# An embedding tower on eight cores: one of the one-hots made by ScalarE, a sixth table split, and dense work moved

## The chip, the cores and the metric

The kernel runs on all 8 cores of one Trainium2 chip. Each core takes 256 of the 2048 samples and does the same program on them; there is no exchange between cores. The metric is the time of one execution on the device in microseconds, that of the slowest core.

## What is computed

26 tables are looked up by index, giving 26 vectors of 128 numbers for each sample. With the dense features (128 numbers) as a 27th vector, all pairwise dot products are taken, and dense features, products and dense features again go through three layers. Cut to the core:

```python
e = jnp.stack([tbl_0[ids[:, 0]], ..., tbl_25[ids[:, 25]]], axis=1)        # (2048, 26, 128)
sd = jnp.einsum('bfd,bd->bf', e, dense)
ss = jnp.einsum('bfd,bgd->bfg', e, e)
iu, ju = jnp.triu_indices(26, k=1)
z = jnp.concatenate([dense, sd, ss[:, iu, ju]], axis=1)
h = jnp.concatenate([z, dense], axis=1)                                    # 607 columns
h = jnp.maximum(h @ W_top1 + b_top1, 0.0)                                  # 512
h = jnp.maximum(h @ W_top2 + b_top2, 0.0)                                  # 256
y = h @ W_top3
```

## The kernel before

**Tiles.** A core's 256 samples are two tiles of 128 (`U = 2`, index u). The vectors are needed with the 128 numbers on the partitions; they are collected in `slots`.

**Picks.** The 13 smallest tables (1000 or 1250 rows; index i, 0 to 12) are loaded whole, in seven transfers (`TABLE_LOADS`; the last three hold tables 4 and 5, tables 6 to 8, and tables 9 to 12), and looked up by matmul: VectorE makes a one-hot (`make_onehot`, L608) by comparing the sample's index, spread over the partitions in PSUM by `spread`, with the row number; TensorE multiplies the table by it in 8 or 10 chunks. A table in `SPLIT` is first parted: ScalarE rounds a high part (`split_hi`, L517), VectorE subtracts for the low part (`split_lo`, L616), and TensorE does two fast matmuls for each chunk (L385, L387). A table not in `SPLIT`, 6 among them, is multiplied unrounded (L378). Five one-hot buffers and four pairs of parts go round.

**Turns.** The 13 other tables are gathered by index by GpSimd, one indirect transfer for each table and tile, 26 in all (L343), in the order of tile and table. Between gathers GpSimd does something (`between_gathers`): it fills a scratch area of 448 columns as a pause (L335), or, at the gathers in `DENSE_WEIGHTS`, adds one third of the two dense parts of the first weights (L326), for which it waits for the weights' transfer `first_sb`. TensorE turns the gathered rows in groups of four, four, four and one (`("turn", u, g)`, L369).

**Order.** `FILLS` lists picks and turns in the order in which TensorE does them: picks 0 to 3, turn 0.0, picks 4 and 5, turn 0.1, picks 6 and 7, turn 0.2, pick 8, turn 0.3, pick 9, turn 1.0, picks 10 and 11, turn 1.1, pick 12; behind these, turns 1.2 and 1.3. Each fills one of three PSUM banks in turn and waits until the fill three places before it has been copied into `slots` by ScalarE (`copy_fill`, L528 to L540). ScalarE works through the same list in order; ahead of the copy of pick i it makes the high parts of all split tables below i + `SPLIT_AHEAD` (4). VectorE has a list of its own, one-hots and low parts by turns, written out by hand. Every engine works strictly in order of its list.

**Products and layers.** `layer1_dense(u)` is the dense part of layer 1: an opening matmul that clears the bank (L418) and four blocks (L421). Tile 1's stands ahead of pick 11, tile 0's ahead of pick 12. Then TensorE does `pair_products(0, 0)`, turn 1.2, `pair_products(0, 1)`, turn 1.3, `pair_products(1, 0)` (L398), `single_products(1)` (L410) and the layers (L434, L443, L452). `pair_products(0, 0)` waits for the copy of pick 12, `pair_products(1, 0)` for that of turn 1.3.

Of the kernel before, what the change touches and what calls it, by code (L numbers as in the profile page):

```python
# [34 lines left out]
HALVES = 2  # L35
BANK = 512
NOH = 13
SPLIT = (2, 4, 5, 7, 8, 9, 10, 11, 12)
NCH, NCH_BIG = 8, 10
BIG = 1  # L40
OH_BUFS = 5
# [7 lines left out]
MOVES_BEFORE_PAIRS = 2  # L49
SPREAD_LATE = 1  # L50
X_SETS = (1, 2)
DENSE_WEIGHTS = (17, 18, 19)
PACED = 26
PAUSE = 448
SEL_BY_POOL = 4
TB = 3
HALVES_FROM = 18
# [71 lines left out]
def build_dlrm_tower(nc, dense_t, ids, ids_picked, tables, table_rows, packed, w_first, w_rest, widths, out):  # L129
# [31 lines left out]
    with ExitStack() as ctx:  # L161
# [11 lines left out]
        row_of = sb("row_of", [P, NCH_BIG], I32)  # L173
        idx = sb("idx", [P, U, F], I32)
        ids_rows = sb("ids_rows", [NOH, B], I32)
        ids_r = sb("ids_r", [NOH, B], F32R)
        sel = sb("sel", [NOH, NOH, P], F32R)
        onehot = [sb(f"onehot{i}", [P, NCH_BIG if i == BIG else NCH, B], F32R) for i in range(OH_BUFS)]
# [58 lines left out]
        x_set = sem("x_set")  # L237
        w_dense_made = sem("w_dense_made")
        dense_slot_made = sem("dense_slot_made")
        onehot_made = sem("onehot_made")  # L240
        hi_made = sem("hi_made")
        lo_made = sem("lo_made")
# [22 lines left out]

        def table(i):
            return tbl_raw[:, slice(*table_chunks(i)), :]

        def table_loaded(i):
            return next(tbl_landed[k] for k, (lo, hi) in enumerate(TABLE_LOADS) if lo <= i < hi), 16  # L270
# [87 lines left out]
        def _(pe):  # L358
            def fill(n):

                if n >= TB:
                    pe.wait_ge(bank_copied, n - TB + 1)
                bank = fill_bank(n)
                if FILLS[n][0] == "turn":
                    _, u, g = FILLS[n]
                    lo, hi = GROUPS[g]
                    pe.wait_ge(rows_landed[u][g], (hi - lo) * 16)
                    for j in range(lo, hi):
                        mm = nc.tensor.transpose(bank[:, (j - lo) * P:(j - lo + 1) * P], rows[u][:, j, :], ident[:])  # L369
                    mm.then_inc(turned, 1)  # L370
                    return
                i = FILLS[n][1]
                pe.wait_ge(onehot_made, i + 1)
                if i not in SPLIT:
                    pe.wait_ge(*table_loaded(i))
                    chunks = table(i).shape[1]
                    for c in range(chunks):
                        mm = nc.tensor.matmul(bank[:, 0:B], table(i)[:, c, :],  # L378
                                              onehot[i % OH_BUFS][:, c, :].bitcast(F32),
                                              start=c == 0, stop=c == chunks - 1)  # L380
                else:
                    pe.wait_ge(lo_made, SPLIT.index(i) + 1)
                    high, low = tbl_hi[SPLIT.index(i) % PARTS], tbl_lo[SPLIT.index(i) % PARTS]
                    for c in range(NCH):
                        nc.tensor.matmul(bank[:, 0:B], high[:, c, :], onehot[i % OH_BUFS][:, c, :],  # L385
                                         start=c == 0, stop=False)
                        mm = nc.tensor.matmul(bank[:, 0:B], low[:, c, :], onehot[i % OH_BUFS][:, c, :],  # L387
                                              start=False, stop=c == NCH - 1)
                mm.then_inc(picked, 1)
# [22 lines left out]
                                              tile_position=(0, q * QUAD))  # L412
                mm.then_inc(gram_made, 1)

            def layer1_dense(u):

                pe.wait_ge(w_dense_made, len(DENSE_WEIGHTS))
                nc.tensor.matmul(l1_out[u][:], sel[0:1, 1, :], sel[0:1, 0:N1, :].rearrange("p k n -> p (k n)"),  # L418
                                 start=True, stop=False)
                for k in range(N1):  # L420
                    nc.tensor.matmul(l1_out[u][:, k * P:(k + 1) * P], w_dense_sb[:, 0, k * P:(k + 1) * P],  # L421
                                     dense[:, u * P:(u + 1) * P], start=False, stop=False)

# [51 lines left out]
            warm(WARM_AFTER, P)  # L475
            pe.wait_ge(ident_made, 1)
            for n in range(EARLY_FILLS):
                if FILLS[n] in (("pick", NOH - 2), ("pick", NOH - 1)):
                    layer1_dense(1 if FILLS[n] == ("pick", NOH - 2) else 0)
                fill(n)  # L480
                if FILLS[n] == ("pick", SPREAD_LATE):
                    pe.wait_ge(onehot_made, -(-(NOH - SPREADS) // 2) * 2)
                    for i in range(SPREADS, NOH):
                        spread(i)
            pe.wait_ge(bank_copied, TILE_0_FILLS)
            pe.wait_ge(dense_slot_made, 1)
            middle, last = range(EARLY_FILLS, len(FILLS))
# [1 line left out]
            fill(middle)  # L489
            pair_products(0, 1)  # L490
            fill(last)
            pe.wait_ge(bank_copied, len(FILLS))
            pair_products(1, 0)
            single_products(1)
# [10 lines left out]
        def _(act):  # L505
            act.dma_start(ids_rows[:], ids_picked).then_inc(ids_rows_landed, 16)
            act.wait_ge(ident_made, 1)
            nc.scalar.copy(sel[:, SEL_BY_POOL:], ident[0:NOH, SEL_BY_POOL:NOH].unsqueeze(2).to_broadcast(
                [NOH, NOH - SEL_BY_POOL, P])).then_inc(sel_rest_made, 1)

            def split_hi(i):

# [51 lines left out]
            def relu2(u):  # L564

                for b in range(N2):
                    act.wait_ge(l2_made, N2 * u + b + 1)
                    nc.scalar.activation(h2[:, u, b * P:(b + 1) * P], l2_out[u][b], ACT.Relu,
                                         bias=b2_sb[:, b:b + 1]).then_inc(h2_made, 1)

            act.wait_ge(dense_landed, 16)
            nc.scalar.copy(slots[:, :, :, 0].rearrange("d u (g n h) -> d (u g) n h", h=2, n=QUAD),  # L572
                           dense[:].rearrange("d (g h n) -> d g n h", h=2, n=QUAD)).then_inc(dense_slot_made, 1)
            ahead = list(SPLIT)
            for n in range(EARLY_FILLS):
                if FILLS[n][0] == "pick":
                    while ahead and ahead[0] < FILLS[n][1] + SPLIT_AHEAD:
                        split_hi(ahead.pop(0))
                copy_fill(n)
            act.wait_ge(x_set, U)  # L580
            act.wait_ge(first_landed, 16)
            act.wait_ge(paused, pauses_before(PACED))
# [18 lines left out]
        def _(dve):  # L601
# [61 lines left out]
            make_onehot(6)  # L663
            split_lo(4)
            split_lo(5)
            for i in range(7, NOH):
                make_onehot(i)
                if i in SPLIT:
                    split_lo(i)
            dve.wait_ge(first_landed, 16)  # L670
            dve.wait_ge(x_set, U)
            choose_from_pairs(0, 0)
# [82 lines left out]
```

## Time and profile before

| | |
|---|---|
| timed runs, us | 75.15, 76.57, 77.95 (median 76.57) |
| profiled execution, us | 74.82 |
| spans of the cores in it, us | 71.1 to 73.1 |
| granted clock of TensorE | 1.0 on all cores |
| TensorE matmul busy, slowest core | 63.9 us of 73.1 |
| VectorE busy | 49.0 us |
| ScalarE busy | 32.7 us |
| GpSimd busy | 42.7 us |

The span runs from the first to the last instruction of a core; the execution's own time is a little longer. Busy shares are averages over stages that have different limits: up to about 47 us the picks keep TensorE and VectorE busy side by side while the loads run, from there on products and layers follow each other. "[1.57 <-DMA ...]" in a row is idle time of the engine just before the instruction, and what ended it.

### The profile page before, as it was taken

The page shows a single profiled execution, that of the slowest core. Times are in us where ns is not written, and L with a number is a line of the kernel's source. Part 1 is how long each engine was busy: PE and PEld are TensorE (multiplying, and loading weights), DVE is VectorE, ACT ScalarE, POOL GpSimd, SP SyncE. Part 2 cuts the span into 40 slices and gives each one's busy share as a digit, 9 for nine tenths or more (in the row PEclk, how much of TensorE's full clock was granted, in tenths as well). Part 3 has the DMA queues.
Part 4 walks back from the last instruction along what each step waited for, and adds up shares of the span by engine and source line. Part 5 has one row for each costly group of instructions (what it writes and reads, how often), then busy time and mean ns, then how long its engine had stood idle before and what let it go on. Part 6 is the DMA issues. An engine that isn't in the chain of part 4 may idle for free.

```text
span 73.1 us, 1708 instructions; the slowest of 8 cores (71.1 to 73.1 us)
## 1 busy us (share of the span) xinstructions
PE 63.9 (87%) x725; PEld 58.3 (80%) x725; DVE 49.0 (67%) x53; ACT 32.7 (45%) x57; POOL 42.7 (58%) x63
## 2 busy tenths in 40 slices
PE   2799999999999999996999999965696949599990
PEld 2689888879989998995999897964586849599960
DVE  0189999999999999968999993000607888600011
ACT  2910001900497992049999304032224795703440
POOL 5599998999999999805899999893000004000000
PEclk9999999999999999999999999999999999999999
DMA  0959999999999999999311111121000000000000
GB/s 1 93 177 287 284 304 308 312 309 341 305 347 350 332 330 315 326 344 322 142 45 36 36 36 36 36 72 45 0 4 9 4 0 9 0 0 0 9 0 1
DMA packets 2453, 10.79 MB, mean 148 GB/s; under 512 B 734, under 2 KB 876, under 8 KB 1932
## 3 DMA queue, kind: packets, MB, share of 16 engines
q1 hardware_dynamic: 1586, 8.95, 39.1%
q0 software_dynamic: 832, 1.71, 8.4%
q8 instruction: 6, 0.10, 0.5%
q14 instruction: 3, 0.02, 0.1%
q10 hardware_dynamic: 26, 0.01, 0.1%
HBM read 10.67 MB, written 0.00 MB: 146 GB/s over the span
## 4 chain that ended last, share of the span: by engine, by line
DMA 43%; POOL 17%; PE 17%; SPq 8%; ACT 5%; DVE 4%; issue 4%
DMA first_sb<-in_w_first_dram 37%; POOL rows L343 11%; DMA rows<-in_tbl_dram,idx 6%; SPq L264 6%; PE gram L398 6%; PE gram L443 5%; PE turn_bank L434 4%; POOL h L335 3%; POOL first_sb L326 3%; DVE x L648 3%; ACT x L557 2%; ACT tbl_raw L545 1%; PE turn_bank L452 1%; SPq L296 1%; PE turn_bank L369 1%
## 5 line engine op out<-in xcount | busy, mean ns | idle before, releaser
L343 POOL DMA_INDIRECT rows<-in_tbl_dram,idx x26 | 27.3, 1051 | 4.9 <-issue 4.1
L608 DVE TENSOR_TENSOR onehot<-gram,row_of 128x2048 fp32r<-128x2048 f32 (+1 forms) x11 | 25.2, 2332 | 1.0 <-PE gram L457 1.0
L378 PE MATMUL turn_bank<-onehot,tbl_raw 128*128 128x256 f32 x68 | 16.3, 400 | 0.0
L378 PEld LDWEIGHTS turn_bank<-onehot,tbl_raw 128*128 128x128 f32 x68 | 13.6, 204 | 1.9
L385 PE MATMUL turn_bank<-onehot,tbl_hi 128*128 128x256 f32 x56 | 14.3, 294 | 0.6 <-ACT slots L540 0.6
L387 PE MATMUL turn_bank<-onehot,tbl_lo 128*128 128x256 f32 x56 | 13.6, 282 | 0.0
L517 ACT CAST tbl_hi<-tbl_raw 128x1024 fp32r<-128x1024 f32 x9 | 9.6, 1063 | 9.0 <-DMA tbl_raw<-in_packed_dram 8.9
L616 DVE TENSOR_TENSOR tbl_lo<-tbl_raw,tbl_hi 128x1024 fp32r<-128x1024 f32 x9 | 10.9, 1218 | 1.0 <-ACT tbl_hi L517 1.0
L385 PEld LDWEIGHTS turn_bank<-onehot,tbl_hi 128*128 128x128 f32 x56 | 10.6, 190 | 1.0 <-ACT slots L540 0.9
L387 PEld LDWEIGHTS turn_bank<-onehot,tbl_lo 128*128 128x128 f32 x56 | 10.7, 191 | 0.0
L335 POOL MEMSET h<- 128x448 f32 x20 | 9.8, 489 | 0.0
L622 DVE COPY_PREDICATED tbl_raw<-first_sb,gram 128x432 f32<-128x432 int32 (+2 forms) x5 | 2.5, 494 | 9.6 <-ACT tbl_raw L545 9.4
L540 ACT COPY slots<-turn_bank 128x256 f32<-128x256 f32 x10 | 6.2, 622 | 3.3 <-PE turn_bank L387 2.8
L355 POOL COPY x<-tbl_raw 32x96 f32<-32x96 f32 x3 | 1.0, 343 | 11.2 <-DVE tbl_raw L622 11.1
L398 PE MATMUL gram<-slots 128*64 128x54 f32 x192 | 6.2, 223 | 1.3 <-ACT slots L540 0.7
L398 PEld LDWEIGHTS gram<-slots 128*64 128x64 f32 x192 | 5.8, 138 | 1.9 <-ACT slots L540 0.9
L653 DVE COPY y_row<-turn_bank 1x128 f32<-1x128 f32 x2 | 0.6, 279 | 7.5 <-PE turn_bank L452 7.5
L369 PE MATMUL turn_bank<-ident,rows 128*128 128x128 f32 x25 | 4.0, 276 | 1.6 <-DMA rows<-in_tbl_dram,idx 1.6
L557 ACT COPY x<-tbl_raw 31x96 f32<-31x96 f32 (+1 forms) x12 | 4.3, 361 | 2.0 <-DVE tbl_raw L622 1.8
L648 DVE COPY x<-tbl_raw 32x96 f32<-32x96 f32 x17 | 4.5, 263 | 0.5
L608 DVE TENSOR_TENSOR onehot<-l_bank,row_of 128x2048 fp32r<-128x2048 f32 x2 | 4.6, 2288 | 0.0
L572 ACT COPY slots<-dense 128x256 f32<-128x256 f32 x1 | 0.7, 651 | 8.6 <-DMA dense<-in_dense_t_dram 8.6
(56 smaller groups left out, 80.5 us busy)
## 6 DMA issues: line engine op xcount, KB each, us to landing
tbl_raw<-in_packed_dram SPq DMA_DIRECT2D x1, 2048.0 KB, 26.1
tbl_raw<-in_packed_dram SPq DMA_DIRECT2D x3, 512.0 KB, 9.5
tbl_raw<-in_packed_dram SPq DMA_DIRECT2D x1, 1536.0 KB, 18.9
rest_sb<-in_w_rest_dram SPq DMA_DIRECT2D x1, 1280.0 KB, 29.7
tbl_raw<-in_packed_dram SPq DMA_DIRECT2D x1, 1024.0 KB, 14.6
tbl_raw<-in_packed_dram SPq DMA_DIRECT2D x1, 640.0 KB, 7.6
first_sb<-in_w_first_dram SPq DMA_DIRECT2D x1, 522.0 KB, 26.8
rows<-in_tbl_dram,idx POOLq DMA_INDIRECT x26, 7.2
```

Of the source, the lines that this page charges most:

```text
L335: nc.gpsimd.memset(pause, 0.0).then_inc(paused, 1)
L343: nc.gpsimd.indirect_dma_start(rows[u][:, n, :], None, tables[t], bass.IndirectOffsetOnAxis(ap=idx[:, u, t:t + 1], axis=0),).then_inc(rows ...
L378: mm = nc.tensor.matmul(bank[:, 0:B], table(i)[:, c, :], onehot[i % OH_BUFS][:, c, :].bitcast(F32), start=c == 0, stop=c == chunks - 1)
L385: nc.tensor.matmul(bank[:, 0:B], high[:, c, :], onehot[i % OH_BUFS][:, c, :], start=c == 0, stop=False)
L387: mm = nc.tensor.matmul(bank[:, 0:B], low[:, c, :], onehot[i % OH_BUFS][:, c, :], start=False, stop=c == NCH - 1)
L398: mm = nc.tensor.matmul(gram[g * PAIR:(g + 1) * PAIR, i * PAIR:i * PAIR + 2 * NS], pair.rearrange("d j f -> d (j f)"), pair[:, :, 0:NS], s ...
L517: nc.scalar.copy(tbl_hi[k % PARTS][:], table(i)).then_inc(hi_made, 1)
L540: nc.scalar.copy(slots[:, :, :, 1 + i], src).then_inc(bank_copied, 1)
L557: nc.scalar.copy(dst, src).then_inc(moved_by_act, 1)
L608: nc.vector.tensor_tensor(onehot[i % OH_BUFS][:, 0:chunks], ids_everywhere(i).unsqueeze(1).to_broadcast([P, chunks, B]), row_of[:, 0:chunk ...
L616: nc.vector.tensor_tensor(tbl_lo[k % PARTS][:], table(i), tbl_hi[k % PARTS][:].bitcast(F32), ALU.subtract).then_inc(lo_made, 1)
L648: nc.vector.tensor_copy(dst, src).then_inc(moved_by_dve, 1)
```

## The change

- Table 6 joins `SPLIT`.
- One-hot 10 (`BY_ACT`) is made by ScalarE: behind the copy of pick 5 (`DISTANCES_BEHIND`) it takes |index - row number| for 8 chunks of 128x256, and from that max(0, 1 - distance), which is 1 on a hit and 0 otherwise, in two halves, one behind the copy of pick 5 and one behind that of pick 6. The negated row numbers are made once at the start. Pick 10 waits for the two halves.
- VectorE's list from table 6 on is written anew: low part 6 ahead of one-hot 7, one-hot 11 ahead of low part 9.
- Tile 0's dense part no longer stands ahead of pick 12: opening and first block come behind pick 12, the other three blocks behind turn 1.3.
- The three dense sums on GpSimd stand at gathers 19, 20 and 21 instead of 17, 18 and 19, and a pause fills 320 columns instead of 448.

```diff
-SPLIT = (2, 4, 5, 7, 8, 9, 10, 11, 12)
+SPLIT = (2, 4, 5, 6, 7, 8, 9, 10, 11, 12)
+BY_ACT = 10
+DISTANCES_BEHIND = 5
-DENSE_WEIGHTS = (17, 18, 19)
+DENSE_WEIGHTS = (19, 20, 21)
-PAUSE = 448
+PAUSE = 320
...
+        def onehots_to(i):
+
+            return i + 1 - (i >= BY_ACT)
...
-                pe.wait_ge(onehot_made, i + 1)
+                if i == BY_ACT:
+                    pe.wait_ge(act_onehot_made, HALVES)
+                else:
+                    pe.wait_ge(onehot_made, onehots_to(i))
...
-            def layer1_dense(u):
-
-                pe.wait_ge(w_dense_made, len(DENSE_WEIGHTS))
+            def layer1_open(u):
+
                 nc.tensor.matmul(l1_out[u][:], sel[0:1, 1, :], sel[0:1, 0:N1, :].rearrange("p k n -> p (k n)"),
                                  start=True, stop=False)
-                for k in range(N1):
+
+            def layer1_dense(u, blocks):
+
+                pe.wait_ge(w_dense_made, len(DENSE_WEIGHTS))
+                for k in blocks:
...
-                if FILLS[n] in (("pick", NOH - 2), ("pick", NOH - 1)):
-                    layer1_dense(1 if FILLS[n] == ("pick", NOH - 2) else 0)
+                if FILLS[n] == ("pick", NOH - 2):
+                    layer1_open(1)
+                    layer1_dense(1, range(N1))
...
+            layer1_open(0)
+            layer1_dense(0, range(1))
             pe.wait_ge(bank_copied, TILE_0_FILLS)
...
             fill(last)
+            layer1_dense(0, range(1, N1))
             pe.wait_ge(bank_copied, len(FILLS))
...
+            def distances():
+
+                act.wait_ge(ids_spread, BY_ACT // 2 + 1)
+                act.wait_ge(minus_row_made, 1)
+                act.wait_ge(picked, BY_ACT - OH_BUFS + 1)
+                for c in range(NCH):
+                    nc.scalar.activation(onehot[BY_ACT % OH_BUFS][:, c, :], ids_everywhere(BY_ACT), ACT.Abs,
+                                         bias=minus_row[:, c:c + 1]).then_inc(distance_made, 1)
+
+            def ones_from_distances(part):
+
+                act.wait_ge(distance_made, NCH)
+                at = onehot[BY_ACT % OH_BUFS][:, part * NCH // HALVES:(part + 1) * NCH // HALVES, :]
+                nc.scalar.activation(at, at.bitcast(F32), ACT.Relu,
+                                     bias=ones[:, 0:1], scale=-1.0).then_inc(act_onehot_made, 1)
...
+            act.wait_ge(row_of_made, 2)
+            nc.scalar.activation(minus_row[:], row_of[:, 0:NCH], ACT.Copy, scale=-1.0).then_inc(minus_row_made, 1)
...
                 copy_fill(n)
+                if FILLS[n] == ("pick", DISTANCES_BEHIND):
+                    distances()
+                    ones_from_distances(0)
+                if FILLS[n] == ("pick", DISTANCES_BEHIND + 1):
+                    ones_from_distances(1)
...
             split_lo(5)
-            for i in range(7, NOH):
-                make_onehot(i)
-                if i in SPLIT:
-                    split_lo(i)
+            split_lo(6)
+            make_onehot(7)
+            split_lo(7)
+            make_onehot(8)
+            split_lo(8)
+            make_onehot(9)
+            dve.wait_ge(distance_made, NCH)
+            make_onehot(11)
+            split_lo(9)
+            split_lo(10)
+            make_onehot(12)
+            split_lo(11)
+            split_lo(12)
```

## Rows read from the trace of the kernel before

**Rows 1.** Spans and granted clock of the cores.

```profile
core 1: 73.1 us, clock 1.000
...
core 3: 71.4 us, clock 1.000
```

**Rows 2.** Chain of waits, core 1: start us, us, what.

```profile
5.39 0.55 SPq L264
...
6.74 26.84 DMA first_sb<-in_w_first_dram
...
47.49 4.24 DMA rows<-in_tbl_dram,idx
```

**Rows 3.** Timeline of TensorE, core 1: start us, us, engine, line, operation, count [idle before].

```profile
27.12 3.62 PE L378 MATMUL turn_bank<-onehot,tbl_raw 128*128 128x256 f32 x16
...
33.71 0.39 PE L385 MATMUL turn_bank<-onehot,tbl_hi 128*128 128x256 f32 x1 [0.63 <-ACT slots L540]
...
35.75 0.36 PE L385 MATMUL turn_bank<-onehot,tbl_hi 128*128 128x256 f32 x1
...
44.05 0.49 PE L418 MATMUL l_bank<-sel 1*128 1x512 f32 x1
...
45.39 0.36 PE L385 MATMUL gram<-onehot,tbl_hi 128*128 128x256 f32 x1
...
48.22 2.08 PE L398 MATMUL gram<-slots 128*64 128x54 f32 x64 [0.68 <-ACT slots L540]
...
55.39 2.08 PE L398 MATMUL gram<-slots 128*64 128x54 f32 x64 [0.64 <-ACT slots L531]
```

**Rows 4.** Work by stretch, core 1: stretch, length, busy us of PE, PEld, DVE, ACT, POOL.

```profile
22.60:34.82 12.22, 11.59 (x85) 10.94 (x84) 11.21 (x8) 7.90 (x11) 8.75 (x12) 1.00 0.98 329
```

**Rows 5.** Timeline of ScalarE, core 1.

```profile
1.44 1.28 ACT L508 ACT_TABLE_LOAD   x1 [1.44 <-PEq L688]
...
22.62 0.65 ACT L540 COPY slots<-turn_bank 128x256 f32<-128x256 f32 x1 [0.38 <-PE turn_bank L378]
...
24.29 1.05 ACT L517 CAST tbl_hi<-tbl_raw 128x1024 fp32r<-128x1024 f32 x1
...
63.01 0.66 ACT L562 ACTIVATE tbl_raw<-l_bank 128x256 f32<-128x256 f32 x2
```

**Rows 6.** Timeline of VectorE, core 1.

```profile
23.21 2.29 DVE L608 TENSOR_TENSOR onehot<-gram,row_of 128x2048 fp32r<-128x2048 f32 x1
...
26.55 2.29 DVE L608 TENSOR_TENSOR onehot<-l_bank,row_of 128x2048 fp32r<-128x2048 f32 x1
...
33.18 1.23 DVE L616 TENSOR_TENSOR tbl_lo<-tbl_raw,tbl_hi 128x1024 fp32r<-128x1024 f32 x1 [1.01 <-ACT tbl_hi L517]
```

**Rows 7.** Issues of transfers, core 1: size, us from issue to landing (tables 6 to 8).

```profile
tbl_raw<-in_packed_dram SPq DMA_DIRECT2D x1, 1536.0 KB, 18.9
```

**Rows 8.** Timeline of ScalarE, core 3.

```profile
25.34 1.05 ACT L517 CAST tbl_hi<-tbl_raw 128x1024 fp32r<-128x1024 f32 x1 [0.74 <-DMA tbl_raw<-in_packed_dram]
```

**Rows 9.** Timeline of TensorE, core 3.

```profile
48.17 2.08 PE L398 MATMUL gram<-slots 128*64 128x54 f32 x64 [0.69 <-ACT slots L540]
...
53.74 2.08 PE L398 MATMUL gram<-slots 128*64 128x54 f32 x64 [0.64 <-ACT slots L531]
```

**Rows 10.** Timeline of GpSimd, core 1.

```profile
33.65 1.17 POOL L326 TENSOR_TENSOR first_sb<-first_sb 128x171 f32<-128x171 f32 x1 [2.65 <-DMA first_sb<-in_w_first_dram]
...
39.32 0.96 POOL L343 DMA_INDIRECT rows<-in_tbl_dram,idx  x1 [0.16 <-issue]
...
47.49 0.95 POOL L343 DMA_INDIRECT rows<-in_tbl_dram,idx  x1 [0.17 <-issue]
```

**Rows 11.** Groups of instructions, core 1: busy us, mean ns of one | idle before.

```profile
L335 POOL MEMSET h<- 128x448 f32 x20 | 9.8, 489 | 0.0
...
L330 POOL MEMSET x<- 128x384 f32 x2 | 0.9, 434 | 0.0
```

**Rows 12.** DMA queues, page: packets, MB, share of the 16 engines' span.

```profile
q0 software_dynamic: 832, 1.71, 8.4%
```

More of the change, by code:

```diff
@@ L175, in build_dlrm_tower @@
         ids_rows = sb("ids_rows", [NOH, B], I32)
+        minus_row = sb("minus_row", [P, NCH])
         ids_r = sb("ids_r", [NOH, B], F32R)
@@ L239, in build_dlrm_tower @@
         dense_slot_made = sem("dense_slot_made")
+        minus_row_made = sem("minus_row_made")
+        distance_made = sem("distance_made")
+        act_onehot_made = sem("act_onehot_made")
         onehot_made = sem("onehot_made")
```

## The prediction

> **What bounds the kernel now.** I read the spans of the cores first: the slowest is core 1 with 73.1 us, and core 3 stands here for those near the middle, with 71.4 us [rows 1]. TensorE's granted clock is 1.000 in all of them, its upper level, so nothing below turns on it. The profiled execution took 74.82 us, that is 1.7 us around the longest span; the median of the three timed runs, 76.57 us, lies 1.75 us above it.
>
> Then the chain of waits, to see who ends last. It runs through the load of the first weights, which lands at 33.58 us, then down GpSimd's list of gathers to the 25th, issued at 47.49 and landed 4.24 us later [rows 2]. TensorE's timeline shows what that is worth. On core 1 it goes from the products of tile 0, half 0 (48.22 us) to the products of tile 1 (55.39), 7.17 us. Core 3, which found its rows there, does the same stretch from 48.17 to 53.74, 5.57 us [rows 3, 9]. So the late gather costs core 1 about 1.6 us, and other cores nothing at that place. What follows the products of tile 1 takes 17.7 us on both cores (73.1 - 55.39 and 71.4 - 53.74), and the change doesn't touch it. Whatever the change brings must therefore be read off one moment, the start of `pair_products(1, 0)`.
>
> Ahead of these products TensorE is busy nearly without a break. The reader should see which waits lie just behind it. ScalarE's copy of pick 6 releases TensorE at 33.71 after 0.63 us of waiting [rows 3]. VectorE needs 3.34 us for a one-hot and the low part that goes with it (23.21 to 26.55), against some 2 us that a split pick takes on TensorE (33.71 to 35.75 with a one-instruction turn in it); it is a little ahead, no more [rows 3, 6].
>
> **The change, part by part.**
>
> *Table 6 split.* An unsplit pick takes 3.62 us, a split one 2.04, so TensorE is given some 1.5 us [rows 3]. It can't keep them: it already waits at 33.71. The price is one more high part on ScalarE (1.05 us) and one more low part on VectorE. What matters is where they stand. `SPLIT_AHEAD` puts the high part of table 6 ahead of the copy of pick 3, and it needs the load of tables 6 to 8. That load was issued at 5.39 and took 18.9 us, so it is there at 24.29 [rows 2, 7], which is when ScalarE starts the high part of table 7 now [rows 5]. On core 3 ScalarE waited for it until 25.34 [rows 8]. The copy of pick 3, now at 22.62, goes behind this wait, and so does pick 5, which needs its bank. On VectorE `split_lo(6)` stands ahead of `make_onehot(7)`, and VectorE reaches it at 23.2, when it now starts one-hot 7 [rows 6]. It will wait for the load and the high part. Queued behind it are all later one-hots and low parts, and TensorE waits for those.
>
> The load itself comes a little later, because ten shorter fills bring the gathers 1.2 us forward by then. The gathers' queue has 8.4% of the 16 DMA engines' span for 26 gathers [rows 12], 0.24 us each; three quarters of one more by then are 0.17 us. For the load at 33.58 two more gathers have gone by, 0.45 us.
> The Trainium skill (DMA: Bandwidth & Descriptors, "Queues, rings and completion order") says that a DMA engine takes turns between the queues that have work, packet by packet. By that rule an extra gather costs the loads no more than its own engine time, which is what I took; without it the 0.17 would be 0 and the sum lower by as much.
>
> *One-hot 10 to ScalarE, and VectorE's new order.* This removes 2.2 us from VectorE, but after the wait above, and behind it the order is changed: one-hot 11 stands ahead of low part 9. From low part 6 to the end of low part 9 VectorE does four one-hots (7, 8, 9, 11) and four low parts: 4 x 3.34 = 13.4 us [rows 6]. For core 1:
> 24.29 + 0.17 (load) + 1.1 (high part 6 and a hand-over) = 25.55, + 13.4 = 38.95, so pick 9 starts at about 39.05 where it starts at 35.75 now: 3.3 us later [rows 3].
>
> ScalarE's share: eight distances of 128x256 read from PSUM and two steps of 128x1024. The trace has no Abs. From below the nearest row is the ReLU of 128x256, two in 0.66 us, 0.33 each; from above the strided copy of 128x256, 0.65 [rows 5]. I take 0.33, since source, width and the dense destination are those of the ReLU: 2.65 us. The two steps are like the high part, 1.05 each. What ScalarE does now from the copy of pick 3 to that of pick 7 is 7.90 us of work [rows 4]. Adding high part 6 (0.95, overlapped), the distances 2.65 and the steps 2.05 gives 13.55 us from 24.46, so pick 7's bank is free at 38.0 and TensorE reaches pick 9 at about 38.2. That is 0.8 us ahead of VectorE's 39.05, and this is the cover: the distances cost nothing up to 0.43 us each; at 0.65 they cost 8 x 0.32 - 0.8 = 1.8 us. GpSimd and the loads wait for none of it. The small negation at the start (128x8) lies in ScalarE's long first wait.
>
> *Tile 0's dense part.* Its five matmul groups take 1.34 us between the last turn and pick 12 (44.05 to 45.39). The opening matmul and one block, some 0.65 us, now fill the 0.68 us in which TensorE waits for pick 12's copy; the other three blocks, some 0.69, fill the 0.64 us before 55.39 [rows 3]. So 1.34 us really go, and without these gaps they would come back whole.
>
> *Dense sums two gathers later, fills of 320.* A fill of 448 columns takes 489 ns, one of 384 434 ns [rows 11]; by that slope 320 takes about 375, 0.115 us less, in an interval of 0.95 + 0.49 + 0.17 = 1.6 us. GpSimd idles 2.65 us before the first sum at 33.65 [rows 10], and 14 fills ahead of it give 1.6 more: room for two gathers. Behind the landing, the three sums with their gathers keep their 5.67 us (33.65 to 39.32), but they carry gathers 20 to 22 of 26 now. The 25th is issued at 39.3 + 0.45 + 3 x 1.49 = 44.2 instead of 47.49, and lands by 48.5 at the 4.24 us of now. It will be wanted at 52. The 1.6 us of core 1 are gone, with 3.7 us of slack.
>
> **The sum.** From pick 9 to the products of tile 0 is 48.22 - 35.75 = 12.47 us now, 11.13 without the dense part, and 5.57 more to those of tile 1 with the rows there. Core 1: 39.05 + 11.13 + 5.57 = 55.75 against 55.39, a span of 73.5. Core 3, with its load at 25.34 + 0.17: pick 9 at 40.1, products of tile 1 at 56.8 against 53.74, a span of 74.5 us. Core 3 becomes the slowest: 1.4 us over the 73.1 of now, so about 76.2 us for an execution like the profiled one (74.82). Both gains (1.34 and 1.6) are real, and both are eaten by VectorE's late start on low part 6.
> For the median I don't add the whole 1.75 us by which it lies above the profile: if some of it is late gathers, they no longer count. I add half, 0.9: **77.1 us**, +0.7%.
>
> **Rivals.** *A, late gathers decide: faster.* The rows of core 1 show a bound that is the 25th gather's landing, and the change takes 3.3 us off it. It wins wherever the gather lands over 1.4 us later than here (4.24 us), since then the slowest core of before is beyond 74.5. That the timed runs are up to 3 us longer than the profile speaks for it; against it, core 3 has no such wait. If the whole 1.75 us are of this kind, after is 76.2 at a load as in core 3, and 75.2 at one as in core 1; I put 75.6.
> *B, ScalarE is the bound: slower.* At 0.65 us for a distance, 1.8 us more: 79. ScalarE loads a table once, 1.28 us [rows 5], and then does copies and ReLUs; if Abs needed another, two loads (there and back) would add 2.6 us to ScalarE's 38.2, 1.8 net, again 79.
> The Trainium skill (ScalarE: Activation LUTs, "Table sets: the hidden batching unit") says that copy, ReLU and Abs are in every table set. By that rule no load is added; no row here has an Abs.
> *C, the load is early.* If tables 6 to 8 landed by 22.1, VectorE would not wait, pick 9 would start about 1.5 us earlier (then ScalarE is next), and the time would be some 74.7 us. The two landings that I can read, 24.29 and 25.34, speak against it.
> *D, the moved parts don't matter* isn't a case of its own: it is my forecast with gains and losses nearer each other.
>
> **How the numbers follow.** Forecast 0.57 at 77.1, with a range of its own from 75.8 (load as on core 1, none of the 1.75) to 78.3 (all of the 1.75 and the load 0.5 later). A 0.25 at 75.6, B 0.13 at 79, C 0.05 at 74.7. 2% is about what a measurement of this kernel can tell: 75.0 and 78.1. Faster: C, half of A, 0.02 of the forecast: 0.20. Slower: nearly all of B and a quarter of the forecast: 0.26. Within: 0.54. The range 75.0 to 79.1 leaves out C, some of A and the worst of B.
>
> **What the profile would show.** VectorE waiting 2 to 3.5 us for ScalarE's high part ahead of low part 6; pick 9 on TensorE at 39 to 40, released by low part 9; no wait of a turn for rows; distances of 0.33 us and one table load; 1.3 us less between the last turn and pick 12. Pick 9 before 38 would refute my sum, and so would a ScalarE copy as the last release of pick 9, which is B. If the slowest core still waited for rows, the gathers didn't gain what I gave them.

## The result, and the profile after

| | before | changed |
|---|---|---|
| timed runs, median, us | 75.99 (75.15 to 77.95) | 76.69 (76.39 to 77.54) |
| ratio, 95% interval | | 1.019 [1.010, 1.028] |
| profiled execution, us | 74.82 | 77.54 |
| spans of the cores in it, us | 71.1 to 73.1 | 72.8 to 75.8 |
| products of tile 1 start, mean of the cores, us | 54.13 | 56.13 |
| pick 9 starts, mean of the cores, us | 35.45 | 39.53 |

The change makes the kernel 1.9% slower. Ratios, here and below, are of the fast executions of each kernel alone, since in some executions of any kernel one core or more takes a few per cent longer; the medians of all four executions lie only 0.9% apart. A second measurement, beside other runs of before (the last experiment below), gave 1.030 [1.015, 1.045]. The profiled execution of the changed kernel is its longest one, because on core 3 the load of tables 6 to 8 came 1.5 us later than in the profile of before. So I read core 3, the slowest, beside core 1, and measure from the load where I can.

Spans of the cores (rows 1 are those of before):

```profile
core 1: 72.8 us, clock 1.000
...
core 3: 75.8 us, clock 0.977
```

ScalarE's timeline, core 3: start us, us, engine, line, operation, count, and idle before it. The first row is the only table load.

```profile
1.44 1.28 ACT L528 ACT_TABLE_LOAD   x1 [1.44 <-PEq L740]
...
26.85 1.05 ACT L553 CAST tbl_hi<-tbl_raw 128x1024 fp32r<-128x1024 f32 x1 [2.37 <-issue]
27.80 0.60 ACT L576 COPY slots<-turn_bank 128x256 f32<-128x256 f32 x1
...
32.01 3.01 ACT L537 ACTIVATE onehot<-gram,minus_row 128x256 fp32r<-128x256 f32 x8
35.06 1.15 ACT L544 ACTIVATE onehot<-onehot,ones 128x1024 fp32r<-128x1024 f32 x1
```

VectorE's timeline, core 3:

```profile
27.93 1.23 DVE L659 TENSOR_TENSOR tbl_lo<-tbl_raw,tbl_hi 128x1024 fp32r<-128x1024 f32 x1 [2.69 <-ACT tbl_hi L553]
29.07 2.28 DVE L651 TENSOR_TENSOR onehot<-gram,row_of 128x2048 fp32r<-128x2048 f32 x1
...
40.13 2.35 DVE L659 TENSOR_TENSOR tbl_lo<-tbl_raw,tbl_hi 128x1024 fp32r<-128x1024 f32 x2
```

TensorE's timeline, core 3:

```profile
28.45 0.39 PE L398 MATMUL turn_bank<-onehot,tbl_hi 128*128 128x256 f32 x1 [1.74 <-ACT slots L576]
...
38.17 0.38 PE L398 MATMUL turn_bank<-onehot,tbl_hi 128*128 128x256 f32 x1 [0.77 <-ACT slots L576]
40.57 0.33 PE L379 MATMUL gram<-ident,rows 128*128 128x128 f32 x1 [0.23 <-ACT slots L576]
41.50 0.36 PE L398 MATMUL turn_bank<-onehot,tbl_hi 128*128 128x256 f32 x1 [0.59 <-DVE tbl_lo L659]
...
52.53 2.08 PE L411 MATMUL gram<-slots 128*64 128x54 f32 x64
54.53 0.66 PE L379 MATMUL turn_bank<-ident,rows 128*128 128x128 f32 x4
...
58.10 2.08 PE L411 MATMUL gram<-slots 128*64 128x54 f32 x64
```

The chain can be followed through the three fences. ScalarE idles 2.37 us and starts high part 6 at 26.85; this core's trace doesn't record the landing of the load, but high part 6 is the first use of its buffer and needs only the load, and on core 1, below, the row names it. The copy of pick 3 comes behind it at 27.80, and pick 5 on TensorE waits 1.74 us for that bank. VectorE has idled 2.69 us when it begins low part 6 at 27.93. Its fixed list then runs without a gap; low part 9 is the first of the two at 40.13, and pick 9 follows at 41.50, released by it. ScalarE had let turn 0.3 go at 40.57, 0.8 us before low part 9 was ready. The eight distances took 0.38 us each.

Core 1 has the same shape with an earlier load. Its timelines of ScalarE and TensorE, beside the 35.75 and 55.39 of [rows 3]:

```profile
23.49 1.06 ACT L553 CAST tbl_hi<-tbl_raw 128x1024 fp32r<-128x1024 f32 x1 [2.16 <-DMA tbl_raw<-in_packed_dram]
```

```profile
38.52 0.35 PE L398 MATMUL turn_bank<-onehot,tbl_hi 128*128 128x256 f32 x1 [0.95 <-DVE tbl_lo L659]
...
49.55 2.08 PE L411 MATMUL gram<-slots 128*64 128x54 f32 x64
52.14 2.08 PE L411 MATMUL gram<-slots 128*64 128x54 f32 x64
55.13 2.08 PE L411 MATMUL gram<-slots 128*64 128x54 f32 x64
```

From high part 6 to pick 9 it is 15.03 us on core 1 and 14.65 on core 3; over the eight cores it is 14.64 to 15.04. No turn waits for rows on any core: from the products of tile 0 to those of tile 1 it is 5.58 us on core 1, where it was 7.17. GpSimd on core 3 starts its last gather at 48.32, where it was 49.00 before, even with two slow gathers ahead (1.97 and 2.43 us). On core 1 the 25th gather is issued at 42.75; 44.2 was forecast. A fill takes 381 ns; 375 was forecast.

```profile
48.32 0.95 POOL L353 DMA_INDIRECT rows<-in_tbl_dram,idx  x1 [0.16 <-issue]
```

```profile
L345 POOL MEMSET h<- 128x320 f32 x20 | 7.6, 381 | 0.0
```

### The profile page after: what moved, and what is told of

Read it like the earlier page. It is cut to its first block, busy times and chain, and to the rows that moved or that the text cites. A ratio compares the mean times of both kernels' runs of the same rounds, so it can differ in the third digit from the quotient of the medians.

```text
span 75.8 us, 1721 instructions; the slowest of 8 cores (72.8 to 75.8 us)
## 1 busy us (share of the span) xinstructions
PE 65.2 (86%) x725; PEld 58.7 (77%) x725; DVE 48.2 (64%) x53; ACT 38.3 (50%) x69; POOL 42.1 (56%) x63
## 4 chain that ended last, share of the span: by engine, by line
PE 35%; DMA 18%; DVE 18%; issue 12%; ACT 9%; SPq 5%
DMA tbl_raw<-in_packed_dram 18%; DVE onehot L651 10%; PE gram L411 8%; PE gram L459 5%; DVE tbl_lo L659 4%; ACT tbl_hi L553 4%; PE turn_bank L450 4%; SPq L270 3%; DVE x L691 3%; PE turn_bank L398 3%; PE gram L398 3%; PE turn_bank L400 3%; PE gram L400 3%; ACT x L593 2%; PE turn_bank L379 2%
## 5 line engine op out<-in xcount | busy, mean ns | idle before, releaser
L353 POOL DMA_INDIRECT rows<-in_tbl_dram,idx x26 | 29.5, 1133 | 5.0 <-issue 3.9
L651 DVE TENSOR_TENSOR onehot<-gram,row_of 128x2048 fp32r<-128x2048 f32 (+1 forms) x10 | 23.0, 2337 | 1.0 <-PE gram L473 1.0
L398 PE MATMUL turn_bank<-onehot,tbl_hi 128*128 128x256 f32 x64 | 17.3, 306 | 3.8 <-ACT slots L576 2.5
L398 PEld LDWEIGHTS turn_bank<-onehot,tbl_hi 128*128 128x128 f32 x64 | 13.0, 204 | 4.8 <-ACT slots L576 3.0
L400 PE MATMUL turn_bank<-onehot,tbl_lo 128*128 128x256 f32 x64 | 16.6, 295 | 0.0
L659 DVE TENSOR_TENSOR tbl_lo<-tbl_raw,tbl_hi 128x1024 fp32r<-128x1024 f32 x10 | 12.0, 1220 | 4.5 <-ACT tbl_hi L553 4.3
L400 PEld LDWEIGHTS turn_bank<-onehot,tbl_lo 128*128 128x128 f32 x64 | 13.1, 204 | 0.0
L391 PE MATMUL turn_bank<-onehot,tbl_raw 128*128 128x256 f32 x52 | 12.5, 399 | 0.3 <-DMA tbl_raw<-in_packed_dram 0.3
L391 PEld LDWEIGHTS turn_bank<-onehot,tbl_raw 128*128 128x128 f32 x52 | 10.4, 203 | 2.0 <-issue 0.5
L345 POOL MEMSET h<- 128x320 f32 x20 | 7.6, 381 | 0.0
```

The lines of the kernel that those rows point to most:

```text
L345: nc.gpsimd.memset(pause, 0.0).then_inc(paused, 1)
L353: nc.gpsimd.indirect_dma_start(rows[u][:, n, :], None, tables[t], bass.IndirectOffsetOnAxis(ap=idx[:, u, t:t + 1], axis=0),).then_inc(rows ...
L391: mm = nc.tensor.matmul(bank[:, 0:B], table(i)[:, c, :], onehot[i % OH_BUFS][:, c, :].bitcast(F32), start=c == 0, stop=c == chunks - 1)
L651: nc.vector.tensor_tensor(onehot[i % OH_BUFS][:, 0:chunks], ids_everywhere(i).unsqueeze(1).to_broadcast([P, chunks, B]), row_of[:, 0:chunk ...
L659: nc.vector.tensor_tensor(tbl_lo[k % PARTS][:], table(i), tbl_hi[k % PARTS][:].bitcast(F32), ALU.subtract).then_inc(lo_made, 1)
```

## The experiments

Three explanations are put against each other. Theory L: the wait for the load of tables 6 to 8, put in front of low part 6, delays all of VectorE's list and with it pick 9. Rival S: ScalarE's added work is the bound. Rival G: the faster gathers slow the loads. Times are ratios to runs of before on the same chip, with a 95% interval; e1 to e4 ran on one chip, e5 to e10 on another. The starts are means over the eight cores, from TensorE's timeline.

| kernel | ratio | pick 9 | pick 12 | products of tile 1 |
|---|---|---|---|---|
| before | | 35.45 | 45.44 | 54.13 |
| changed | 1.019 [1.010, 1.028] | 39.53 | 47.64 | 56.13 |
| e1: table 6 split alone | 1.018 [1.009, 1.026] | 36.66 | 47.26 | 55.66 |
| e2: one-hot 10 by ScalarE alone | 1.010 [1.000, 1.020] | 36.85 | 46.57 | 54.97 |
| e3: changed, table 6 unsplit | 0.989 [0.982, 0.997] | 36.73 | 44.87 | 53.39 |
| e4: moved dense part and gathers alone | 0.985 [0.976, 0.994] | 35.50 | 44.39 | 52.88 |
| e5: changed, table 6 loaded by itself | 1.002 [0.997, 1.007] | 37.18 | 45.58 | 54.07 |
| e6: changed, low part 9 first | 1.029 [1.021, 1.037] | 39.05 | 47.20 | 55.69 |
| e7: gathers alone | 0.997 [0.993, 1.001] | 35.47 | 45.09 | 53.49 |
| e8: e4, table 9 loaded by itself | 0.986 [0.979, 0.992] | 35.07 | 43.92 | 52.41 |
| e9: moved dense part alone | | 35.32 | 44.13 | 54.35 |
| e10: changed again | 1.030 [1.015, 1.045] | 39.31 | 47.69 | 56.18 |

### e1: table 6 split, nothing else

```diff
-SPLIT = (2, 4, 5, 7, 8, 9, 10, 11, 12)
+SPLIT = (2, 4, 5, 6, 7, 8, 9, 10, 11, 12)
...
             split_lo(5)
+            split_lo(6)
```

> Before, plus table 6 split and nothing else (low part 6 stands ahead of one-hot 7). Theory L (the wait for the load of tables 6 to 8 in front of low part 6 delays VectorE's whole list): VectorE waits 2 to 3 us ahead of low part 6; one-hots 7 to 9 and low part 9 follow, so pick 9 starts near 36.8 us instead of 35.7, and, since one-hot 10 is still VectorE's, pick 12 starts near 46.7 instead of 45.4; the products of tile 1 start 0.8 to 1.5 us later than before on the middle core, span +1, time +1 to +2%. Rival S (ScalarE's eight distances and two steps are what costs): no distances here, so the time is that of before or up to 1.5 us less, as TensorE is given 1.5 us by the split.

1.018: as slow as the whole change, with none of ScalarE's distances in it. VectorE's timeline, core 3, at low part 6, and TensorE's at pick 9:

```profile
26.25 1.23 DVE L616 TENSOR_TENSOR tbl_lo<-tbl_raw,tbl_hi 128x1024 fp32r<-128x1024 f32 x1 [2.75 <-ACT tbl_hi L517]
```

```profile
37.62 0.36 PE L385 MATMUL turn_bank<-onehot,tbl_hi 128*128 128x256 f32 x1 [1.08 <-ACT slots L538]
...
40.95 0.36 PE L385 MATMUL gram<-onehot,tbl_hi 128*128 128x256 f32 x1 [0.75 <-DVE tbl_lo L616]
```

VectorE waits 2.75 us here, and 0.8 to 2.5 us on the other cores. Pick 9 starts 1.2 us later on average, as expected, and pick 12 1.8 us later, where 1.3 were expected. The 1.5 us given to TensorE come back as waits for low parts. (The release of pick 9 is put down to a copy of ScalarE here, that of pick 8, which pick 9 doesn't need; low part 9 ended at 37.5, just ahead of it.) This shows that the sixth split costs as much as the whole change without any work of the distances, and rules S out as the only cause. Whether it is the late load or the added work on VectorE, e5 decides.

### e2: one-hot 10 by ScalarE, nothing else

```diff
+BY_ACT = 10
+DISTANCES_BEHIND = 5
...
+                if FILLS[n] == ("pick", DISTANCES_BEHIND):
+                    distances()
+                    ones_from_distances(0)
+                if FILLS[n] == ("pick", DISTANCES_BEHIND + 1):
+                    ones_from_distances(1)
...
+            make_onehot(9)
+            dve.wait_ge(distance_made, NCH)
+            make_onehot(11)
+            split_lo(9)
+            split_lo(10)
```

> Before, plus one-hot 10 made by ScalarE with VectorE's new order, table 6 unsplit, dense part and gathers as before. Theory L: VectorE doesn't wait at low part 6 (there is none) and low part 9 ends near 36.8, so pick 9 starts near 37 instead of 35.7; products of tile 1 about 0.6 us later on the middle core, the slowest core as before or 0.5 later; time 0 to +1.5%. Rival S: the 5.1 us of added ScalarE work delay the copy of pick 6 and turn 0.1 by 3 us and pick 9 to 38.5 or more, time +2 to +4%, as much as in the whole change.

1.010 at an interval that all but touches 1: a cost, half of e1's. Pick 9 starts at 36.85, 1.4 us later than before; L put it near 37, S at 38.5 or more. But the number fits L by luck. Timelines of core 3, of VectorE, ScalarE and TensorE:

```profile
34.91 2.71 DVE L652 TENSOR_TENSOR tbl_lo<-tbl_raw,tbl_hi 128x1024 fp32r<-128x1024 f32 x2
```

```profile
36.01 0.63 ACT L569 COPY slots<-turn_bank 128x256 f32<-128x256 f32 x1
```

```profile
36.69 0.33 PE L379 MATMUL gram<-ident,rows 128*128 128x128 f32 x1 [0.22 <-ACT slots L569]
37.14 0.38 PE L398 MATMUL turn_bank<-onehot,tbl_hi 128*128 128x256 f32 x1
```

Low part 9, the first of the two, ends at 36.12. Turn 0.3 waits for ScalarE's copy of pick 7, which ends at 36.64, and pick 9 follows it at 37.14. So on all eight cores: low part 9 is ready 0.3 to 1.0 us before pick 9 starts, and turn 0.3 waits 0.2 us for the copy. It is ScalarE's added work that makes pick 9 late here, as S has it, at a smaller price than S named. One-hot 11 in front of low part 9 costs nothing at this place, and the 2.2 us taken off VectorE bring nothing while ScalarE is the bound.

### e3: the changed kernel with table 6 unsplit

```diff
-SPLIT = (2, 4, 5, 6, 7, 8, 9, 10, 11, 12)
+SPLIT = (2, 4, 5, 7, 8, 9, 10, 11, 12)
...
-            split_lo(6)
```

> The changed kernel with table 6 unsplit again and no low part 6. Theory L: pick 9 starts near 37 us against 38.5 to 41.5 in the changed kernel; products of tile 1 about 2 us earlier than there, near 53.5; time 1.5 to 2.5 us under the changed kernel, 0.5 to 1 us under before (ratio to before 0.98 to 1.0). Rival S: pick 9 stays at 38.5 or later and the ratio stays near 1.02.

0.989: without the sixth split the rest of the change is a gain. Pick 9 is 2.8 us earlier than in the changed kernel, the products of tile 1 2.7 us. TensorE's timeline, core 3:

```profile
34.29 0.38 PE L398 MATMUL turn_bank<-onehot,tbl_hi 128*128 128x256 f32 x1 [0.39 <-ACT slots L576]
36.67 0.33 PE L379 MATMUL gram<-ident,rows 128*128 128x128 f32 x1 [0.21 <-ACT slots L576]
```

Only 0.6 us of waiting for ScalarE are left on the way to pick 9 (0.6 to 1.0 over the cores). As in e2, low part 9 is ready 0.3 to 1.1 us before pick 9 on every core: without the sixth split ScalarE is the bound, with it VectorE.

### e4: moved dense part, later sums and shorter fills, nothing else

```diff
-DENSE_WEIGHTS = (17, 18, 19)
+DENSE_WEIGHTS = (19, 20, 21)
-PAUSE = 448
+PAUSE = 320
...
+            layer1_open(0)
+            layer1_dense(0, range(1))
             pe.wait_ge(bank_copied, TILE_0_FILLS)
...
             fill(last)
+            layer1_dense(0, range(1, N1))
```

> Before, plus only the moved dense part of tile 0, the dense sums two gathers later and fills of 320 columns. Both theories: 1.34 us less between the last turn and pick 12, no wait of a turn for rows; products of tile 1 near 52.6 on the middle core against 54.0, the slowest core near 53.5 against 55.4; time 1.3 to 2 us less, ratio 0.975 to 0.985. Rival G (faster gathers slow the table loads by more than 0.5 us): the load of tables 9 to 12 lands a microsecond or more later, pick 8 starts after 34.5, and the ratio is 0.99 or more.

0.985, pick 9 as before (35.50 against 35.45): rival G is refuted, and this version beats both kernels. What the earlier gathers take from the loads, 0.17 us in the prediction's sum, can't be told from the scatter: ScalarE starts the high part of table 9, for which it waits for the load, at 31.36 on average before, at 31.82 here and at 31.43 in e7. TensorE's and VectorE's timelines, core 3, at pick 12:

```profile
44.54 0.36 PE L385 MATMUL gram<-onehot,tbl_hi 128*128 128x256 f32 x1 [0.66 <-ACT slots L538]
```

```profile
43.18 1.21 DVE L623 TENSOR_TENSOR tbl_lo<-tbl_raw,tbl_hi 128x1024 fp32r<-128x1024 f32 x1
```

The dense part's 1.34 us are gone from in front of pick 12, but pick 12 comes only 1.05 us earlier on average, since TensorE now waits for VectorE's low part 12, which ends at 44.39. (The row names ScalarE's copy of turn 1.1, which ends at the same moment; the copy that pick 12 needs is that of pick 10, done at 40.69.)

### e5: the changed kernel with table 6 in a transfer of its own

```diff
-TABLE_LOADS = ((0, 1), (1, 2), (2, 3), (3, 4), (4, 6), (6, 9), (9, 13))
+TABLE_LOADS = ((0, 1), (1, 2), (2, 3), (3, 4), (4, 6), (6, 7), (7, 9), (9, 13))
```

> The changed kernel, with table 6 in a transfer of its own between those of tables 4-5 and 7-8, so that it lands some 1.8 us after tables 4 and 5 (near 21 us) and not with tables 7 and 8 (near 24.5). Table 6 stays split, in the same places. Theory L: VectorE waits 0 to 0.5 us ahead of low part 6, ScalarE's copy of pick 3 isn't held up, pick 9 starts near 37 and the products of tile 1 near 53.4, as without the split (36.7 and 53.4); ratio to before 0.985 to 0.995, 3% under the changed kernel. Rival: the sixth split costs by its work on VectorE and ScalarE, wherever the load lands; pick 9 then stays at 38.5 or later and the ratio at 1.01 to 1.02.

This takes the wait away and leaves the work. VectorE's timeline, core 1: low parts 4, 5 and 6 in one piece.

```profile
20.87 3.56 DVE L659 TENSOR_TENSOR tbl_lo<-tbl_raw,tbl_hi 128x1024 fp32r<-128x1024 f32 x3
```

Pick 9 starts at 37.18, 2.35 us earlier than in the changed kernel and within 0.2 of what was expected. Taking the split away altogether (e3) gave 2.80 us, so the lateness of the load makes 2.35 of them and the work of the sixth split 0.45. The ratio is 1.002; the changed kernel had 1.019 first, and 1.030 on this chip (e10), so that the gain is 1.7 to 2.8%. 0.985 to 0.995 was expected, and that missed. Part of what is missing is something new. Work by stretch, core 1; the columns are those of [rows 4], and behind POOL come granted clock, DMA share and GB/s:

```profile
30.00:35.00 5.00, 3.28 (x27) 2.84 (x25) 5.00 (x4) 4.97 (x10) 4.10 (x7) 1.00 0.98 335
35.00:37.70 2.70, 2.70 (x17) 2.68 (x17) 2.66 (x3) 2.70 (x5) 2.53 (x3) 0.68 0.34 122
37.70:42.00 4.30, 4.30 (x32) 4.25 (x31) 4.30 (x4) 4.30 (x6) 3.96 (x5) 0.80 0.14 34
```

TensorE was busy 3.28 of 5 us while it waited for ScalarE's copies, and then its granted clock fell to the lower level, 1.2 GHz, for a while; in these stretches the mean is 0.68 and 0.80. A split pick's matmuls then start 0.21 us apart, not 0.12. From pick 9 to pick 12 it is 8.86 us on this core and 8.12 on core 0, whose clock stayed up. Six of the eight cores had such a fall; four of them paid 0.4 to 0.7 us behind pick 9, on the other two the fall was over by then. In e3, where TensorE waits 0.6 to 1.0 us in this place, no core had one.

### e6: the changed kernel with low part 9 ahead of one-hot 11

```diff
-            make_onehot(11)
             split_lo(9)
+            make_onehot(11)
             split_lo(10)
```

> The changed kernel with low part 9 ahead of one-hot 11 on VectorE, so that low part 9 is ready 2.2 us earlier. If VectorE's new order is a cause by itself, pick 9 starts 2 us earlier (near 37.3) and the ratio falls to 0.995. If ScalarE is right behind, as its release of turn 0.3 in the profile says (turn 0.3 waited 0.2 us for the copy of pick 7, pick 9 then 0.6 to 1.0 us for low part 9), pick 9 gains no more than those 0.6 to 1.0 us, and ScalarE's copy becomes its last release; pick 12 may gain as much; ratio 1.005 to 1.015.

In time this gave no gain: 1.029, above what I expected, with an interval that overlaps that of the changed kernel's second measurement. The trace settles the question of the order all the same. TensorE's timeline, core 3: pick 9 starts as soon as the copy of pick 7 has let turn 0.3 go.

```profile
39.17 0.33 PE L379 MATMUL gram<-ident,rows 128*128 128x128 f32 x1 [0.21 <-ACT slots L576]
39.61 0.39 PE L398 MATMUL turn_bank<-onehot,tbl_hi 128*128 128x256 f32 x1
```

High part 6 started at 25.44 on this core, so pick 9 comes 14.2 us behind it, where the changed kernel has 14.64 to 15.04; five of the eight cores are like this one. So ScalarE stands right behind VectorE. The other three show where some of the half microsecond went in this profile, which is of the longest execution. On cores 1 and 2 the clock fell, and it is 14.66 and 14.93 us. On core 5 it is 16.42, because ScalarE idled ahead of the copy of pick 5:

```profile
32.15 0.59 ACT L576 COPY slots<-turn_bank 128x256 f32<-128x256 f32 x1 [2.15 <-PE turn_bank L400]
```

TensorE had begun the turn behind that pick at 28.74, so what held the copy isn't shown. Nor is it shown for the other executions what kept their time up.

### e7: gathers alone

```diff
-DENSE_WEIGHTS = (17, 18, 19)
+DENSE_WEIGHTS = (19, 20, 21)
-PAUSE = 448
+PAUSE = 320
```

> Before, plus only the dense sums two gathers later and fills of 320 columns; tile 0's dense part stays ahead of pick 12. No turn waits for rows; on the cores that had no such wait nothing changes, so products of tile 1 near 53.6 on the middle core and the slowest core near 54.5 against 55.4; ratio 0.99 to 1.0. With the dense part moved as well the ratio was 0.985; if the gathers were all of it this run shows 0.985, if the moved dense part is all of it 1.0.

0.997, with 1 inside the interval. On all eight cores it is 5.57 us from the products of tile 0 to those of tile 1: earlier gathers help the cores that waited for rows, and nothing else.

### e8: the version of e4 with table 9 in a transfer of its own

```diff
-TABLE_LOADS = (..., (6, 9), (9, 13))
+TABLE_LOADS = (..., (6, 9), (9, 10), (10, 13))
```

> The best kernel so far (before, plus moved dense part, later sums and fills of 320) with table 9 in a transfer of its own ahead of tables 10 to 12. There ScalarE's high part of table 9 waits for the load of tables 9 to 12 until 31 to 32 us, with the copy of pick 6 behind it, and pick 8 waits for that copy (0.56 us on one core). With the load near 27 this wait goes: pick 8 starts when pick 7 ends, products of tile 1 near 52.3 on average against 52.9, the slowest core 0.5 to 1.3 us earlier; ratio to before 0.975 to 0.985. Rival: pick 12 is bound by VectorE's low part 12 (cycle of 3.34 us a table, no wait to remove on most cores), then no change from 0.985.

The wait in front of pick 8 is gone, and the products of tile 1 start at 52.05 to 52.88 on all cores against 52.14 to 54.40; the ratio is e4's, 0.986 against 0.985. The trace bears the mechanism out, the time can't tell the two apart. Pick 12 on core 7 shows what is next:

```profile
43.56 0.36 PE L385 MATMUL gram<-onehot,tbl_hi 128*128 128x256 f32 x1 [0.58 <-DVE tbl_lo L623]
```

### e9: moved dense part alone

```diff
-                if FILLS[n] in (("pick", NOH - 2), ("pick", NOH - 1)):
-                    layer1_dense(1 if FILLS[n] == ("pick", NOH - 2) else 0)
+                if FILLS[n] == ("pick", NOH - 2):
+                    layer1_open(1)
+                    layer1_dense(1, range(N1))
...
+            layer1_open(0)
+            layer1_dense(0, range(1))
             pe.wait_ge(bank_copied, TILE_0_FILLS)
...
             fill(last)
+            layer1_dense(0, range(1, N1))
```

> Before, plus only tile 0's dense part moved behind pick 12 and turn 1.3; gathers and fills as before. If the 1.34 us between the last turn and pick 12 really go, pick 12 starts at 44.1 on the middle core; but VectorE's low part 12 ends near 44.4 there, so only some 0.8 us can be had: pick 12 near 44.5, a wait of 0.4 to 0.7 us in front of it. The gathers stay late: turn 1.2 waits for its rows on more cores than before (the 25th lands near 50.5 to 51.7, turn 1.2 is now reached near 49.4), so the products of tile 1 gain 0 to 0.8 us by core and the slowest core nothing; ratio 0.99 to 1.0. If the moved dense part alone brings the 0.985 of the pair, the gathers were not needed.

Its median was 75.60 us beside 74.55 of before, and its shortest execution 74.22 us beside 73.69; there is no interval. The time shows no gain, and can't show more than that. TensorE's timelines of core 1 and core 3 at turn 1.2:

```profile
51.12 0.63 PE L369 MATMUL turn_bank<-ident,rows 128*128 128x128 f32 x4 [1.34 <-DMA rows<-in_tbl_dram,idx]
```

```profile
51.24 0.63 PE L369 MATMUL turn_bank<-ident,rows 128*128 128x128 f32 x4 [1.84 <-DMA rows<-in_tbl_dram,idx]
```

Pick 12 starts 1.3 us earlier than before (44.13); 44.5 was expected, since low part 12 was to hold it back longer. Then all eight cores wait 1.3 to 1.8 us for rows. The gain is given back whole at the next wait. On core 3 the clock fell behind this wait too, and its products of tile 1 start at 56.31, where the next latest core has 54.66:

```profile
48.00:51.20 3.20, 1.40 (x48) 1.27 (x44) 0.97 (x2) 0.52 (x1) 1.73 (x3) 1.00 0.18 46
...
53.00:55.00 2.00, 2.00 (x44) 2.00 (x41) 0.00 (x0) 0.00 (x0) 0.00 (x0) 0.50 0.00 0
```

With e4 and e7 this accounts for the pair. The gathers alone give 0.3% with 1 inside the interval, the dense part alone nothing that was measured, together they give 1.5%. The traces show why: with the dense part moved TensorE is early and waits for rows, and the earlier gathers take that wait away.

### e10: the changed kernel again

> The changed kernel again, beside the same runs of before as the dense part alone. Theory L: on every core pick 9 starts 14.6 to 15.0 us after the high part of table 6 starts on ScalarE; ratio 1.01 to 1.03. A core whose load lands 1 us earlier is 1 us earlier at pick 9 and at the products of tile 1.

1.030 [1.015, 1.045]. From high part 6 to pick 9 it is 14.6 to 15.0 us again (core 3: 25.31 to 40.05; core 7: 25.27 to 40.27). On two cores the clock fell where nothing hides it. Work by stretch, core 7:

```profile
32.00:36.00 4.00, 2.08 (x16) 1.64 (x15) 4.00 (x3) 3.97 (x9) 1.93 (x4) 1.00 0.87 309
36.00:40.00 4.00, 3.38 (x16) 3.38 (x16) 4.00 (x4) 4.00 (x7) 3.65 (x5) 0.50 0.23 73
40.00:42.00 2.00, 2.00 (x11) 2.00 (x11) 2.00 (x3) 1.90 (x4) 1.83 (x3) 0.50 0.13 39
```

It has 9.24 us from pick 9 to pick 12, against 8.12 on core 0, whose clock stayed up, so 1.1 us more, and it is the slowest core of that execution (75.7 us).

## Why the prediction was right, and where it missed

- **The mechanism held.** The forecast said that VectorE would wait 2 to 3.5 us at low part 6, and that pick 9 would follow the load by 14.6 us. Measured: waits of 1.3 to 3.2 us (two cores under 2, where the load came early), 2.69 on core 3, and 14.64 to 15.04 us. Pick 9 was to start at 39 to 40, released by low part 9; it starts at 38.52 to 41.50 and 39.53 on average, and where TensorE waits for it low part 9 is the release. For core 1 it put the products of tile 1 at 55.75; they start at 55.13, the load having come 1.0 us earlier than assumed. For core 3 it put 56.8; they start at 58.10 with a load 1.34 us later. That this wait causes the loss is shown twice: without the split (e3) and with the split but an early load (e5) pick 9 comes 2.8 and 2.35 us earlier. Rival C, the early load, didn't come: the earliest high part 6 in the two profiles of the changed kernel starts at 23.49, and C asked for 22.1.
- **ScalarE's share.** Each distance was to cost 0.33 us and costs 0.38; the steps 1.15, not 1.05. The cover was to be 0.8 us; on the five cores that were at the upper clock at this place TensorE waited 0.6 to 1.0 us for low part 9, and e6 shows ScalarE as next. The prediction counts the distances as free under this cover, and in the changed kernel they are. By themselves they are not: in e2, without the sixth split, ScalarE's work puts pick 9 1.4 us later and costs 1.0% of the time. The Trainium skill (ScalarE: Activation LUTs, "Table sets: the hidden batching unit") has Abs in every table set; the trace agrees, with one load of 1.28 us. Rival B, at 0.13, didn't come.
- **The gathers.** No wait for rows, as forecast. They were worth 1.6 us to one core of the profile, and in time 0.3% with 1 inside the interval (e7). Rival A, at 0.25, is refuted: before's longer runs don't make the changed kernel win.
- **The dense part.** In the changed kernel the 1.34 us go: from pick 9 to the products of tile 0 it is 11.03 us on both cores, 11.13 forecast. What I didn't say is that in the kernel before VectorE's low part 12 stands right behind them, so that pick 12 waits for it up to 0.7 us and comes 1.05 us (e4) or 1.31 us (e9) earlier, and that without the gathers all of it would return at turn 1.2 (e9).
- **The step that failed: the clock.** "TensorE's granted clock is 1.000 in all of them ..., so nothing below turns on it." In the changed kernel it falls on four cores in the first profile and on five in the second, behind the waits that the change makes. In the first profile the stretch lay ahead of pick 9 and VectorE hid it; in the second two cores paid 1.0 to 1.1 us.
- **The term that was mis-sized: from the profile's own time to the median.** 76.2 over 74.82 is 1.018, and 1.019 was measured. Taking only half of the 1.75 us over to the changed kernel, for late gathers that would no longer count, made 1.007 of it. The median of before was itself 75.99 with one run more, so that 77.1 fell near 76.69 by luck, by two errors of opposite sign: a ratio too small on a base too large. The 1.75 us were hardly a property of the kernel: in the three later measurements, on two chips, the median of before was 74.34, 73.95 and 74.55 us, below the profiled 74.82, and taking the late gathers away (e7) changed it by 0.3%.
- **The range.** The lower end of the forecast's own range, 75.8 "(load as on core 1, none of the 1.75)", doesn't follow from its terms: they give 73.5 + 1.7 = 75.2, the figure used under A. The upper end comes to 78.45, not 78.3.

## What to carry to other kernels

Before work is moved to an idle engine or a faster form, find what it must wait for, and what stands behind it in that engine's list: here 1.1 us of cheap work behind a late load delayed thirteen microseconds of VectorE's list, and a transfer cut in two spared most of it. A start at the forecast time doesn't prove the forecast's reason (e2): look at what released it. Two edits that each show no gain by themselves can be worth 1.5% together, when each removes the wait that swallows the other's gain; so undo parts of a change in pairs, and not only one by one. And waits on TensorE can cost twice, once as waits and once as a lower clock behind them.

## What was not expected of the hardware

TensorE's granted clock fell from its upper level (2.4 GHz) to the lower one (1.2 GHz) though on the cores where it fell the engine had never stood still for more than 2.2 us at a time. On core 3 of the changed kernel it was busy 2.26 of 4 us, in pieces, and then ran at 0.50 for 3.4 us:

```profile
26.00:30.00 4.00, 2.26 (x19) 2.06 (x19) 2.07 (x2) 3.15 (x4) 3.67 (x6) 1.00 0.98 335
30.00:33.40 3.40, 3.40 (x19) 3.40 (x18) 3.40 (x3) 3.40 (x8) 2.98 (x4) 0.50 0.95 288
```

The Trainium skill (TensorE: Matmul & The Clock Gate, "Part 1: The HAM clock gate") says that the clock is set by how busy TensorE has lately been. The traces agree so far: in the profiles of before, e1, e2, e3, e4, e7 and e8 no core fell; the falls are in the changed kernel, e5 and e6, where TensorE waits for ScalarE several times in a row, and behind the 1.84 us of e9. The executions without a profile say the same by their mean clock: it is below 1 on four to six cores in all eight executions of the changed kernel, and on a single core in 3 of 33 of before and in one of four each of e2 and e8. What decides on which core it falls isn't shown. Core 0 of the changed kernel waited 1.75 and 0.78 us at the place where core 2 waited 1.74 and 0.78, and only core 2 fell; in e1, waits of up to 1.8 us left every core at 1.000.
